# Counting the path columns straight from the state ring, in a time-warping and feed-forward kernel

## The chip, the cores and the metric

The kernel runs on one core of a Trainium2 chip. Times are device microseconds of that core for one execution; a smaller time is better. The profile of one execution shows every engine: PE is TensorE (PEld its weight loads), DVE is VectorE, ACT is ScalarE, POOL is GpSimd, SP is SyncE, which here only issues transfers.

## What is computed

The input is `x` and `ctx`, both 4 x 1024 x 512. First a cross attention by dynamic time warping: for each of the 4 sequences the Euclidean distances D between the rows of `ctx` and the rows of the normalised `x` (1024 x 1024), the warping cost, a walk back along the cheapest path, and a scatter of the context rows along that path.

```python
r = d_ij + jnp.minimum(jnp.minimum(up, left), diag)        # forward, over all cells
choice = jnp.argmin(jnp.stack([cd, cu, cl]))               # backward, from the last cell to the origin
expanded = jnp.zeros((T_large, d)).at[j_idx].add(small[i_idx] * valid)
x = x + expanded
```

Then a feed-forward step on the normalised result: a token shift, three 512 x 512 products, `out = sigmoid(xr W_r) * (relu(xk W_k)^2 W_v)`, and a last addition.

## The kernel before, in words

The forward pass runs on VectorE as a skewed wave: 128 partitions hold 4 sequences x 32 column segments of 32 columns (`W = 32`), and 1120 steps (`NT`) move the wave through all rows. It leaves one choice value for each cell, kept in `choice` and, for all but the last two blocks, in a scratch in memory. A block is 64 steps (`TB`); there are 18 blocks, `k` = 0 to 17, and block 17 has 32 steps.

The backward pass, which is what changes, runs the 1120 steps in reverse. In step `t` VectorE does two instructions: a scan (L1167), which reads one row of `ring` (128 rows, 34 values wide, bf16) and one row of `choice` and writes another row of `ring` through an fp8 view of its high bytes, and a shuffle (L1171), which carries the border value to the next segment. A row of `ring` says for each column whether it lies left of the path, on it, or right of it. Two counts come of each row: the first and the last column of the path in that row.

ScalarE, TensorE and SP follow VectorE block by block, from `k` = 17 down to 0, each in the order of its own instruction list:

- VectorE signals `bwd_block` when a block is done, at the first step of the next one.
- ScalarE copies the block's 64 x 32 high bytes into `hist` as FP16 numbers (L732, signal `hist_ready`).
- TensorE adds the 32 columns: a constant from `beside` (L963) and then 32 matmuls with an identity matrix (L965). Each takes one column of `hist` for all 64 rows, every value twice, so 128 columns of output: row and count interleaved.
- ScalarE rounds the two counts of each row by adding and taking off a large number (L736 to `cmid`, L742 to `cnt`, signal `cnt_rounded`).
- SP writes `cnt` to a scratch in memory, and in blocks 12, 8, 4 and 0 (`STAGE_BLOCK`) reads it back, skewed, into `cun` (L433). In these blocks TensorE turns the gathered counts into path borders (`row_counts`, L934 to L937), between filler matmuls (`busy`, L829).
- In blocks 12 to 1 (`UNIT_AT`) one unit of the scatter is computed as a product with a 0/1 matrix: ScalarE builds its mask from the path borders (L713, L715, L717), TensorE multiplies eight tiles (`early_expand`, L951) and then runs 22 filler matmuls, and ScalarE empties the tiles (L725). GpSimd adds them to memory-loaded `x` by transfers.

VectorE waits for ScalarE in one place of the pass: at the first step of block `k` it waits until the copy of block `k + 2`, whose ring rows it is going to overwrite, is done (L1166). At the end it waits for the last path borders (L1178), copies them (L1181), and the rest of the scatter and the feed-forward part follow.

Of the kernel before, what the change touches and what calls it, by code (L numbers as in the profile page):

```python
# [6 lines left out]
FP16 = mybir.dt.float16  # L7
FP8 = mybir.dt.float8e5
FP8E4 = mybir.dt.float8e4
U8 = mybir.dt.uint8  # L10
FP32R = mybir.dt.float32r
ALU = mybir.AluOpType
ACT = mybir.ActivationFunctionType
# [2 lines left out]
P = 128  # L16
# [13 lines left out]
RR = 8  # L30
BIG = 1e30
GAIN = 2.0**113
INSIDE, BESIDE = 120, 36
SPREAD, DIAG, UP = 2.0**-96, 2.0**-116, 2.0**-100
MAGIC = 12582912.0
NTILE = B * N // P
# [42 lines left out]
def dtw_ffn_kernel(nc, x, ctx_in, w_r, w_k, w_v, mu_r, mu_k, out):  # L79
    with ExitStack() as es:  # L80
# [60 lines left out]
        rrow = sb("rrow", [P, RR, W + 2])  # L141
        mrow = sb("mrow", [P, RR, W + 1])
        padm = sb("padm", [P, NT - N], BF16)
        cmid = sb("cmid", [P, 2, TB])
        cnt = sb("cnt", [P, 2, 2, TB])
        path = sb("path", [P, 2, UC, B])
        etmp = sb("etmp", [P, 4, C])
# [32 lines left out]
        pitch = RING * (W + 2) // 2  # L180
        ring = part(reg_b, 22720, pitch, "p (t w) -> p t w", BF16, t=RING)
        ring_out = part(reg_b, 22720, pitch, "p (t w z) -> p t w z", FP8E4, t=RING, w=W + 2)[:, :, :, 1]
        ring_bytes = part(reg_b, 22720, pitch, "p (t w z) -> p t w z", U8, t=RING, w=W + 2)[:, :, :, 1]

        hist = part(reg_b, 22720 + pitch, W * TB, "p (a t w) -> p a t w", FP16, a=2, w=W)
        beside = part(reg_b, 22720 + pitch + W * TB, TB, "p (t q) -> p t q", FP16, q=2)
        cun = part(reg_b, 27072, 2 * UC * P, "p (q i) -> p q i", q=2)  # L190

        wnat = etmp[:, :, :]
# [57 lines left out]
        w_rest = sem("w_rest")  # L250
        w_split = sem("w_split")
        bwd_block = sem("bwd_block")
        hist_ready = sem("hist_ready")
        cnt_in_psum = sem("cnt_in_psum")
        cnt_taken = sem("cnt_taken")
        cnt_rounded = sem("cnt_rounded")
# [69 lines left out]
        def _(sp):  # L326
# [88 lines left out]
            for k in reversed(range(NBLK)):  # L415
                i = NBLK - 1 - k

                sp.wait_ge(bwd_block, i + 1)
                if k >= 2:
                    load_choice(k - 2)  # L420
                sp.wait_ge(cnt_rounded, i + 1)
                sp.dma_start(cnt_h[:, :, TB * k:TB * k + LEN[k]], cnt[:, k % 2, :, 0:LEN[k]])\
                  .then_inc(cnt_written[k % 2], 16)
                if k in STAGE_BLOCK:
                    stage = STAGE_BLOCK.index(k)
                    sp.wait_ge(cnt_written[1], 16 * (i // 2 + 1))
                    sp.wait_ge(cnt_written[0], 16 * ((i + 1) // 2))
                    if stage:
                        sp.wait_ge(path_in_psum, stage)
                    for b in range(B):  # L430
                        src = bass.AP(cnt_scr.tensor, SEG * b * NT + SKEW * (SEG - 1) + P * STAGES[stage] + 1,
                                      [[NT - SKEW, SEG], [P * NT - 1, 2], [1, P * UC]])
                        sp.dma_start(cun[SEG * b:SEG * b + SEG], src).then_inc(cun_loaded, 16)  # L433
            for g in range(FG):
                sp.wait_ge(y_ready, FT * (g + 1))
# [4 lines left out]
        def _(pool):  # L440
# [50 lines left out]

            pool.wait_ge(turned_in_psum, TURN_X[5] + GT)
            after(pool.memset(part(reg_b, 22720, 2 * pitch), 0.0))
            after(pool.memset(beside[:, :, 1], BESIDE))
            r = NT % RING
            after(pool.memset(ring[:, r, 1:W + 2], GAIN))
            for b in range(B):
                q = ring[SEG * b:SEG * b + SEG, r, W + 1:W + 2]
# [57 lines left out]
        def _(act):  # L556
# [170 lines left out]
            for k in reversed(range(NBLK)):  # L727
                i, at, n = NBLK - 1 - k, TB * (k % 2), LEN[k]
                act.wait_ge(bwd_block, i + 1)
                if i >= 2:  # L730
                    act.wait_ge(cnt_in_psum, i - 1)
                act.activation(hist[:, k % 2, 0:n], ring_bytes[:, at:at + n, 1:W + 1], ACT.Copy).then_inc(hist_ready, 1)  # L732
                act.wait_ge(cnt_in_psum, i + 1)
                if i:
                    act.wait_ge(cnt_rounded, i)
                act.activation(cmid[:, :, 0:n], ps[k % 2][:, 0:2 * n].rearrange("p (t q) -> p q t", q=2), ACT.Identity,  # L736
                               bias=magic[:, 0:1], scale=1.0 / INSIDE).then_inc(cnt_taken, 1)
                if i >= 2:

                    act.wait_ge(cnt_written[k % 2], 16 * (i // 2))  # L740
                act.wait_ge(cnt_taken, i + 1)
                act.activation(cnt[:, k % 2, :, 0:n], cmid[:, :, 0:n], ACT.Identity, bias=magic[:, 1:2])\  # L742
                    .then_inc(cnt_rounded, 1)
                if k in UNIT_AT:
                    u = UNIT_AT[k]
                    if u % B == 0:
                        act.wait_ge(path_in_psum, 1 + u // B)
                        after(act.activation(path[:, :, :, :], ps[4][:, 0:2 * UC * B]
                                             .rearrange("p (q i b) -> p q i b", q=2, i=UC), ACT.Copy))
                        if u:  # L750
                            act.wait_ge(early_in_psum, JT * (u - 1))
                        for step in range(3 * UC):
                            path_part(u, step // 3, step % 3)
                    if u % B < B - 1 and u:
                        act.wait_ge(early_in_psum, JT * u)
                    for m in range(JT):
                        take_early(u, m)
                        if u % B < B - 1 and m < 3 * UC:
                            path_part(u + 1, m // 3, m % 3)
# [64 lines left out]
        def _(pe):  # L824
# [131 lines left out]
            pe.wait_ge(zero_ready, 2)  # L956
            for k in reversed(range(NBLK)):
                i, at, n = NBLK - 1 - k, TB * (k % 2), LEN[k]
                pe.wait_ge(hist_ready, i + 1)
                if i >= 2:  # L960
                    pe.wait_ge(cnt_rounded, i - 1)
                sums = ps[k % 2][:, 0:2 * n].rearrange("p (t q) -> p t q", q=2)
                pe.matmul(sums, identb[:, :], beside[:, 0:n], start=True, stop=False)  # L963
                for j in range(W):
                    last = pe.matmul(sums, identb[:, :], hist[:, k % 2, 0:n, j].unsqueeze(2).broadcast_to([P, n, 2]),  # L965
                                     start=False, stop=(j == W - 1))
                last.then_inc(cnt_in_psum, 1)
                if k in STAGE_BLOCK:
                    busy(18, 5)
                    row_counts(STAGE_BLOCK.index(k))  # L970
                    busy(14, 5)
# [36 lines left out]
                return last  # L1008

            every = slice(None)  # L1010
            pe.wait_ge(cnt_rounded, NBLK)
            pe.wait_ge(early_taken, JT * EARLY)
            pe.wait_ge(path_ready, 1)
            expand(0)
# [35 lines left out]
        def _(dve):  # L1050
# [103 lines left out]
            for t in reversed(range(NT)):  # L1154
# [4 lines left out]
                if i and t % TB == TB - 1:  # L1159
# [1 line left out]
                    if k < NBLK - 2:  # L1161
                        dve.wait_ge(choice_loaded[k % 2], 16 * ((NBLK - 1 - k) // 2))
                    dve.sem_inc(bwd_block, 1)
                if t % TB == TB - 1 and k < NBLK - 2:

                    dve.wait_ge(hist_ready, NBLK - 2 - k)  # L1166
                dve.tensor_tensor_scan(ring_out[:, t % RING, 1:W + 2], choice[:, t % RING, :],  # L1167
                                       ring[:, (t + 1) % RING, 1:W + 2], ring[:, (t + 1) % RING, 0:1],
                                       ALU.max, ALU.mult).then_inc(dve_step, 1)

                dve.stream_shuffle(ring[:, (t - 1) % RING, 0:1], ring[:, (t + 1) % RING, W + 1:W + 2],  # L1171
                                   [SEG - 1] + list(range(SEG - 1))).then_inc(dve_step, 1)
            dve.wait_ge(dve_step, 2 * NT)
            dve.sem_inc(bwd_block, 1)
# [117 lines left out]
```

## Time and profile before

| what | us |
|---|---|
| time, median of 3 runs | 1446.24 (1446.21 to 1446.6) |
| the profiled execution's own time | 1446.21 |
| its span, first to last instruction | 1444.4 |
| VectorE busy | 1272.5 (88%) |
| TensorE busy | 1006.0 (70%) |
| ScalarE busy | 599.0 (41%) |
| GpSimd busy | 182.5 (13%) |

Busy times are sums over the whole span; the phases of the kernel differ much, and an engine's share says nothing of which wait ends last in a phase. The granted clock is that of TensorE, as a share of full speed; records of matmuls overlap, because they are pipelined.

### The profile page before, as it was taken

To read this page: it belongs to the slowest core of one execution; us is meant where nothing else is said; L and a number is where in the kernel's file an instruction comes from. 1 tells how busy PE (TensorE), PEld (TensorE's weight loads), DVE (VectorE), ACT (ScalarE), POOL (GpSimd) and SP (SyncE) were. 2 spreads that over 40 slices of the span, in tenths; PEclk is the share of its full clock that TensorE was granted. 3 is DMA by queue.
4 is the path that set the end of the run, shared out by engine and by line. 5 is a ranking of instruction groups with operands and counts; after the bars stand their busy time and mean duration, and the time that the engine had idled before them with its cause. 6 is when DMAs were issued, how large, how long until landed. Compare 5 with 4: busy or idle time off the path is not lost.

```text
span 1444.4 us, 21230 instructions
## 1 busy us (share of the span) xinstructions
PE 1006.0 (70%) x4591; PEld 689.4 (48%) x4608; DVE 1272.5 (88%) x9613; ACT 599.0 (41%) x899; POOL 182.5 (13%) x192
## 2 busy tenths in 40 slices
PE   6788999872833344323012289799798899999998
PEld 4664333321311111223001256466565788888886
DVE  6589999999999999999999999989792788686673
ACT  4335554423323333111101157375572455555553
POOL 5010000000000000000000001011010334443432
PEclk9889999996966666565555589899899999999999
DMA  8337555645468887448201138679385001010001
GB/s 306 45 41 139 146 133 103 125 74 110 81 146 219 219 219 190 74 74 263 74 18 35 35 81 209 158 159 228 92 191 135 1 29 59 30 59 30 30 17 43
DMA packets 199105, 159.67 MB, mean 111 GB/s; under 512 B 149152, under 2 KB 154272, under 8 KB 195904
## 3 DMA queue, kind: packets, MB, share of 16 engines
q1 hardware_dynamic: 171728, 73.61, 24.5%
q0 software_dynamic: 8048, 42.49, 12.8%
q10 hardware_dynamic: 19200, 42.21, 8.8%
q8 instruction: 37, 0.61, 0.2%
q14 instruction: 92, 0.75, 0.2%
HBM read 80.84 MB, written 52.28 MB: 92 GB/s over the span
## 4 chain that ended last, share of the span: by engine, by line
DVE 52%; PE 30%; ACT 10%; issue 4%; DMA 3%; SPq 0%; POOL 0%; ACTq 0%; POOLq 0%; DVEq 0%
DVE rrow L1130 19%; PE ps L1006 17%; DVE rrow L1126 11%; DVE reg_b L1134 5%; DVE reg_b L1138 5%; DVE reg_b L1167 5%; DVE mrow L1123 4%; DVE reg_b L1171 3%; PE ps L965 3%; PE ps L951 3%; PE ps L988 2%; ACT slot L717 2%; ACT work L715 2%; ACT work L713 2%; PE ps L829 1%
## 5 line engine op out<-in xcount | busy, mean ns | idle before, releaser
L1167 DVE TENSOR_TENSOR_SCAN reg_b<-reg_b 128x33 fp8e4<-128x33 bf16 x1120 | 324.8, 290 | 13.3 <-ACT reg_b L732 11.3
L1130 DVE TENSOR_TENSOR_SCAN rrow<-mrow,rrow,reg_b 128x33 f32<-128x33 f32 x1120 | 320.2, 286 | 0.0
L872 PE MATMUL ps<-reg_a,reg_b 128*128 128x512 f32 x448 | 211.8, 616 | 16.3 <-ACT reg_b L619 15.6
L1123 DVE TENSOR_TENSOR mrow<-rrow 128x32 f32<-128x32 f32 x1120 | 216.1, 193 | 0.6
L1126 DVE STREAM_SHUFFLE rrow<-rrow 128x1 f32<-128x1 f32 x1120 | 169.5, 151 | 0.2 <-issue 0.2
L1171 DVE STREAM_SHUFFLE reg_b<-reg_b 128x1 bf16<-128x1 bf16 x1120 | 169.5, 151 | 0.1
L872 PEld LDWEIGHTS ps<-reg_a,reg_b 128*128 128x128 f32 x448 | 82.7, 195 | 111.3 <-issue 95.2
L632 ACT ACTIVATE reg_b<-reg_b,magic 128x2048 bf16<-128x2048 f16 (+1 forms) x18 | 35.2, 1958 | 222.1 <-DVEq L1122 207.3
L1138 DVE TENSOR_TENSOR reg_b<-mrow,rrow 128x64 fp8e5<-128x64 f32 x560 | 113.3, 202 | 0.0
L1134 DVE TENSOR_TENSOR reg_b<-rrow 128x64 fp8e5<-128x64 f32 x560 | 113.1, 202 | 0.0
L829 PE MATMUL ps<-iota,identw 128*128 128x512 bf16 x421 | 104.5, 407 | 6.7 <-POOL eps L461 5.5
L963 PE MATMUL ps<-reg_b,identb 128*128 128x128 f16 (+1 forms) x18 | 4.4, 243 | 147.3 <-ACT reg_b L732 147.3
L951 PE MATMUL ps<-slot 128*128 128x512 f32 x384 | 98.5, 413 | 9.0 <-ACT slot L717 7.0
L1232 DVE TENSOR_SCALAR etmp<-reg_b,omu 128x256 f32<-128x256 f32 x128 | 40.0, 375 | 64.6 <-ACT reg_b L773 62.0
L511 POOL DMA_DIRECT2D slot<-part_scratch x16 | 15.7, 983 | 624.6 <-DVEq L1141 624.6
L951 PEld LDWEIGHTS ps<-slot 128*128 128x128 f32 x384 | 75.2, 200 | 29.0 <-ACT slot L717 8.5
L835 PE MATMUL ps<-ident,reg_b 128*128 128x128 f32 x240 | 40.6, 324 | 66.1 <-DMA reg_b<-in_ctx 38.9
L904 PE MATMUL ps<-halves,minus 128*128 128x512 f32 x32 | 32.1, 1004 | 69.2 <-ACT halves L677 69.0
L1006 PE MATMUL ps<-xk_high,w_high_part 128*128 128x256 f32 x256 | 73.1, 286 | 3.0 <-POOL xk_low L538 3.0
L963 PEld LDWEIGHTS ps<-reg_b,identb 128*128 128x128 f16 x18 | 1.8, 99 | 153.5 <-ACT reg_b L732 104.9
L829 PEld LDWEIGHTS ps<-iota,identw 128*128 128x128 bf16 x438 | 44.7, 105 | 62.8 <-issue 17.0
L1006 PE MATMUL ps<-xk_low,w_high_part 128*128 128x256 f32 x256 | 73.2, 286 | 0.0
(158 smaller groups left out, 2283.9 us busy)
## 6 DMA issues: line engine op xcount, KB each, us to landing
reg_b<-in_ctx SPq DMA_DIRECT2D x16, 1024.0 KB, 8.9
d_scratch<-reg_b ACTq DMA_DIRECT2D x64, 256.0 KB, 4.8
part_scratch<-halves ACTq DMA_DIRECT2D x32, 512.0 KB, 5.5
slot<-part_scratch POOLq DMA_DIRECT2D x16, 1024.0 KB, 11.1
reg_b<-d_scratch SPq DMA_DIRECT2D x56, 256.0 KB, 7.2
reg_a<-etmp POOLq DMA_DIRECT2D x12, 1024.0 KB, 7.2
reg_a<-reg_b POOLq DMA_DIRECT2D x12, 1024.0 KB, 9.0
choice_scratch<-reg_b ACTq DMA_DIRECT2D x16, 528.0 KB, 5.6
```

Source lines behind the costliest of these rows:

```text
L829: pe.matmul(ps[bank][:, :], identw[:, :], filler, start=True, stop=True)
L872: pe.matmul(ps[q % 4][:, :], ctxT[n % 2][:, k, P * b:P * b + P], xnT[:, k, N * b + C * h:N * b + C * h + C], start=(k == 0), stop=False)
L951: last = pe.matmul(dst, pm[u % 2][:, i, P * m:P * m + P], parts[u % 2][:, i, h], start=(i == 0 and h == 0), stop=(i == UC - 1 and h == 1))
L965: last = pe.matmul(sums, identb[:, :], hist[:, k % 2, 0:n, j].unsqueeze(2).broadcast_to([P, n, 2]), start=False, stop=(j == W - 1))
L1006: last = pe.matmul(dst, a[i][at_a(c)], b[j][at_b(c)], start=((i, j, c) == terms[0]), stop=((i, j, c) == terms[-1]))
L1123: dve.tensor_tensor(mrow[:, r, 0:W], rrow[:, (r - 1) % RR, 1:W + 1], rrow[:, (r - 1) % RR, 0:W], ALU.min).then_inc(dve_step, 1)
L1126: dve.stream_shuffle(rrow[:, (r + 2) % RR, 0:1], rrow[:, (r - 1) % RR, W + 1:W + 2], list(range(1, SEG)) + [0]).then_inc(dve_step, 1)
L1130: dve.tensor_tensor_scan(rrow[:, r, 1:W + 2], mrow[:, r, :], dring[:, k % 2, t % TB, :], rrow[:, r, 0:1], ALU.min, ALU.add).then_inc(dve_s ...
L1134: dve.tensor_tensor(pair_down(raw_up, t - 2), pair(rrow, r - 3, 1, W + 1), pair(rrow, r - 3, 0, W), ALU.is_lt, saturate=False).then_inc(dv ...
L1138: dve.tensor_tensor(pair_down(raw_leaves, t - 3), pair(mrow, r - 3, 0, W), pair(rrow, r - 3, 0, W), ALU.is_le, saturate=False).then_inc(dv ...
L1167: dve.tensor_tensor_scan(ring_out[:, t % RING, 1:W + 2], choice[:, t % RING, :], ring[:, (t + 1) % RING, 1:W + 2], ring[:, (t + 1) % RING, ...
L1171: dve.stream_shuffle(ring[:, (t - 1) % RING, 0:1], ring[:, (t + 1) % RING, W + 1:W + 2], [SEG - 1] + list(range(SEG - 1))).then_inc(dve_st ...
```

## The change

The copy to `hist` and the constant `beside` go. TensorE reads the ring itself: `both` is an FP16 view of two halves, `ring` and a new `left` of the same shape, and `left` holds, for each row, the sign of the ring row below it. One half gives the one count, the other half the other. Of every block, for 64 rows:

- ScalarE computes `left` with `Sign` (in even blocks as two instructions, since the row below row 0 is row 127) and signals `left_ready`.
- TensorE does 32 matmuls of 128 columns, each on one column of both halves (`both[:, :, at:at + n, 1 + j]`), so rows 34 values apart, the halves one after the other. Then it waits for the end of its own sums and signals `ring_free`.
- ScalarE rounds only the first count (`cmid`, 64 columns) and copies the second from PSUM; `cnt_rounded` counts two for each block.
- The ring is written one row lower (step `t` reads row `t` and writes row `t - 1`), so the gather's offsets change by one.
- VectorE no longer waits for the copy at the first step of a block. It waits for `ring_free` of block `k + 1` at step `t % 64 == 3` of block `k`, that is ahead of its last four steps.

```diff
-INSIDE, BESIDE = 120, 36
+INSIDE = 2.0**15
...
-        hist = part(reg_b, 22720 + pitch, W * TB, "p (a t w) -> p a t w", FP16, a=2, w=W)
-        beside = part(reg_b, 22720 + pitch + W * TB, TB, "p (t q) -> p t q", FP16, q=2)
+        both = part(reg_b, 22720, 2 * pitch, "p (q t w) -> p q t w", FP16, q=2, t=RING)
+        left = both[:, 1]
...
-                sp.wait_ge(cnt_rounded, i + 1)
+                sp.wait_ge(cnt_rounded, 2 * (i + 1))
...
-                        src = bass.AP(cnt_scr.tensor, SEG * b * NT + SKEW * (SEG - 1) + P * STAGES[stage] + 1,
-                                      [[NT - SKEW, SEG], [P * NT - 1, 2], [1, P * UC]])
+                        src = bass.AP(cnt_scr.tensor, SEG * b * NT + SKEW * (SEG - 1) + P * STAGES[stage],
+                                      [[NT - SKEW, SEG], [P * NT, 2], [1, P * UC]])
...
-            after(pool.memset(beside[:, :, 1], BESIDE))
-            r = NT % RING
+            r = (NT - 1) % RING
...
-                act.activation(hist[:, k % 2, 0:n], ring_bytes[:, at:at + n, 1:W + 1], ACT.Copy).then_inc(hist_ready, 1)
+                if k % 2:
+                    act.activation(left[:, at:at + n, 1:W + 1], ring[:, at - 1:at - 1 + n, 1:W + 1], ACT.Sign)\
+                       .then_inc(left_ready, 1)
+                else:
+                    act.activation(left[:, 0:1, 1:W + 1], ring[:, RING - 1:RING, 1:W + 1], ACT.Sign)
+                    act.activation(left[:, 1:n, 1:W + 1], ring[:, 0:n - 1, 1:W + 1], ACT.Sign).then_inc(left_ready, 1)
                 act.wait_ge(cnt_in_psum, i + 1)
                 if i:
-                    act.wait_ge(cnt_rounded, i)
-                act.activation(cmid[:, :, 0:n], ps[k % 2][:, 0:2 * n].rearrange("p (t q) -> p q t", q=2), ACT.Identity,
-                               bias=magic[:, 0:1], scale=1.0 / INSIDE).then_inc(cnt_taken, 1)
+                    act.wait_ge(cnt_rounded, 2 * i)
+                act.activation(cmid[:, 0:n], ps[k % 2][:, 0:n], ACT.Identity, bias=magic[:, 0:1], scale=1.0 / INSIDE)\
+                   .then_inc(cnt_taken, 1)
                 if i >= 2:
                     act.wait_ge(cnt_written[k % 2], 16 * (i // 2))
+                act.activation(cnt[:, k % 2, 1, 0:n], ps[k % 2][:, n:2 * n], ACT.Copy).then_inc(cnt_rounded, 1)
                 act.wait_ge(cnt_taken, i + 1)
-                act.activation(cnt[:, k % 2, :, 0:n], cmid[:, :, 0:n], ACT.Identity, bias=magic[:, 1:2])\
-                    .then_inc(cnt_rounded, 1)
+                act.activation(cnt[:, k % 2, 0, 0:n], cmid[:, 0:n], ACT.Identity, bias=magic[:, 1:2])\
+                   .then_inc(cnt_rounded, 1)
...
-                pe.wait_ge(hist_ready, i + 1)
+                pe.wait_ge(left_ready, i + 1)
                 if i >= 2:
-                    pe.wait_ge(cnt_rounded, i - 1)
-                sums = ps[k % 2][:, 0:2 * n].rearrange("p (t q) -> p t q", q=2)
-                pe.matmul(sums, identb[:, :], beside[:, 0:n], start=True, stop=False)
+                    pe.wait_ge(cnt_rounded, 2 * (i - 1))
                 for j in range(W):
-                    last = pe.matmul(sums, identb[:, :], hist[:, k % 2, 0:n, j].unsqueeze(2).broadcast_to([P, n, 2]),
-                                     start=False, stop=(j == W - 1))
+                    last = pe.matmul(ps[k % 2][:, 0:2 * n].rearrange("p (q t) -> p q t", q=2), identb[:, :],
+                                     both[:, :, at:at + n, 1 + j], start=(j == 0), stop=(j == W - 1))
                 last.then_inc(cnt_in_psum, 1)
+                pe.wait_ge(cnt_in_psum, i + 1)
+                pe.sem_inc(ring_free, 1)
...
-                if t % TB == TB - 1 and k < NBLK - 2:
-                    dve.wait_ge(hist_ready, NBLK - 2 - k)
-                dve.tensor_tensor_scan(ring_out[:, t % RING, 1:W + 2], choice[:, t % RING, :],
-                                       ring[:, (t + 1) % RING, 1:W + 2], ring[:, (t + 1) % RING, 0:1],
+                if t % TB == 3 and k < NBLK - 1:
+                    dve.wait_ge(ring_free, NBLK - 1 - k)
+                dve.tensor_tensor_scan(ring_out[:, (t - 1) % RING, 1:W + 2], choice[:, t % RING, :],
+                                       ring[:, t % RING, 1:W + 2], ring[:, t % RING, 0:1],
                                        ALU.max, ALU.mult).then_inc(dve_step, 1)
-                dve.stream_shuffle(ring[:, (t - 1) % RING, 0:1], ring[:, (t + 1) % RING, W + 1:W + 2],
+                dve.stream_shuffle(ring[:, (t - 2) % RING, 0:1], ring[:, t % RING, W + 1:W + 2],
                                    [SEG - 1] + list(range(SEG - 1))).then_inc(dve_step, 1)
```

## Rows read from the trace of the kernel before

**Rows 1.** The page's part 1: busy us (share of the span) xinstructions of each engine.

```profile
PE 1006.0 (70%) x4591; PEld 689.4 (48%) x4608; DVE 1272.5 (88%) x9613; ACT 599.0 (41%) x899; POOL 182.5 (13%) x192
```

**Rows 2.** Line L1167: durations in ns (min/median/max), first and last start in us.

```profile
L1167 DVE TENSOR_TENSOR_SCAN reg_b<-reg_b x1120: 279/290/295, 707.1 to 1084.7; 128x33 fp8e4<-128x33 bf16 x187
```

**Rows 3.** Waits of DVE, 740 to 1260 us: total us, times, longest us.

```profile
DVE reg_b L1167 <- ACT reg_b L732: 11.3, 2, 7.2
```

**Rows 4.** Timeline of DVE, 1084 to 1112 us: start, duration, instruction, [idle before <-releaser].

```profile
1110.51 0.17 DVE L1181 COPY path<-ps 128x16 f32<-128x16 f32 x1 [25.41 <-PE ps L934]
```

**Rows 5.** Timeline of ACT, 700 to 1130 us.

```profile
721.14 0.35 ACT L742 ACTIVATE cnt<-cmid,magic 128x64 f32<-128x64 f32 x1
...
780.34 1.91 ACT L732 ACTIVATE reg_b<-reg_b 128x2048 f16<-128x2048 uint8 x1 [14.27 <-DVEq L1163]
...
822.21 1.91 ACT L732 ACTIVATE reg_b<-reg_b 128x2048 f16<-128x2048 uint8 x1 [14.27 <-DVEq L1163]
...
838.01 0.18 ACT L748 ACTIVATE path<-ps 128x16 f32<-128x16 f32 x1 [9.15 <-PE ps L937]
...
858.48 1.91 ACT L732 ACTIVATE reg_b<-reg_b 128x2048 f16<-128x2048 uint8 x1
...
877.03 1.91 ACT L732 ACTIVATE reg_b<-reg_b 128x2048 f16<-128x2048 uint8 x1
882.80 0.37 ACT L736 ACTIVATE cmid<-ps,magic 128x128 f32<-128x128 f32 x1 [3.86 <-PE ps L965]
883.26 0.40 ACT L742 ACTIVATE cnt<-cmid,magic 128x128 f32<-128x128 f32 x1
...
894.78 1.91 ACT L732 ACTIVATE reg_b<-reg_b 128x2048 f16<-128x2048 uint8 x1
...
908.31 1.90 ACT L732 ACTIVATE reg_b<-reg_b 128x2048 f16<-128x2048 uint8 x1
...
950.52 1.91 ACT L732 ACTIVATE reg_b<-reg_b 128x2048 f16<-128x2048 uint8 x1
...
1000.42 1.90 ACT L732 ACTIVATE reg_b<-reg_b 128x2048 f16<-128x2048 uint8 x1
...
1041.37 1.91 ACT L732 ACTIVATE reg_b<-reg_b 128x2048 f16<-128x2048 uint8 x1
```

**Rows 6.** Timeline of ACT, 1071 to 1130 us.

```profile
1091.30 1.90 ACT L732 ACTIVATE reg_b<-reg_b 128x2048 f16<-128x2048 uint8 x1
```

**Rows 7.** Groups of ACT by line, 822 to 1100 us: busy us, mean ns | idle before.

```profile
L736 ACT ACTIVATE cmid<-ps,magic 128x128 f32<-128x128 f32 x13 | 4.8, 367 | 56.5 <-PE ps L965 56.5
```

**Rows 8.** Timeline of PE, 700 to 1130 us; a row merges several.

```profile
718.76 1.99 PE L965 MATMUL ps<-reg_b,identb 128*128 128x64 f16 x32
...
740.52 3.71 PE L965 MATMUL ps<-reg_b,identb 128*128 128x128 f16 x32
...
879.07 3.70 PE L965 MATMUL ps<-reg_b,identb 128*128 128x128 f16 x32
882.52 6.61 PE L951 MATMUL ps<-slot 128*128 128x512 f32 x28
...
890.73 4.70 PE L829 MATMUL ps<-iota,identw 128*128 128x512 bf16 x21
...
912.38 0.22 PE L963 MATMUL ps<-reg_b,identb 128*128 128x128 f16 x1
```

**Rows 9.** Windows of PE: stretch, its length, PE busy (matmuls), granted clock.

```profile
742.00:744.00 2.00, 2.00 (x21) 0.50 0.00 0
879.20:882.20 3.00, 3.00 (x30) 1.00 0.92 183
```

**Rows 10.** Groups of PE by line and shape, 700 to 1110 us.

```profile
L965 PE MATMUL ps<-reg_b,identb 128*128 128x128 f16 x544 | 63.0, 288 | 0.0
...
L965 PE MATMUL ps<-reg_b,identb 128*128 128x64 f16 x32 | 2.0, 234 | 0.0
```

**Rows 11.** Groups of ACT by line and shape: loads of function tables.

```profile
L790 ACT ACT_TABLE_LOAD x15 | 19.2, 1283 | 0.3
```

## What was predicted

> **What bounds the kernel now.** I read the page's busy times first: VectorE works 88% of the span, so the natural guess is that VectorE sets the time everywhere [rows 1]. The change touches only the backward pass over the alignment, which runs from 707.1 us on [rows 2], so the question is what sets the time there. VectorE's 1120 scans and 1120 shuffles fill nearly all of it, and its waits say little: 11.3 us at line L1167 for ScalarE's history copy, in two pieces of 4.1 and 7.2 us, and then 25.4 us at L1181 for the path [rows 3, 4]. That last wait is the key. VectorE starts its last scan at 1084.7 us [rows 2] and then idles 25.41 us, until 1110.51 [rows 4], when TensorE delivers the last path counts. So the pass doesn't end with VectorE.
>
> ScalarE's rows show where the lead changes hands. The copies of L732 start 20.93 us apart at first (780.34, then two blocks on 822.21), each after idle time ended by VectorE: that is VectorE's pace, 64 steps to a block. The copy at 822.21 (block 12) is the last that waits for VectorE. Those at 858.48, 877.03, 908.31, 950.52, 1000.42, 1041.37 and 1091.30 follow ScalarE's own previous instruction with no idle time [rows 5, 6]. From 822.21 to 1091.30 twelve blocks take 269.1 us, where VectorE alone would need 12 x 20.93 = 251.2. So from block 12 on, a serial loop sets the time: ScalarE copies the block's bytes (1.91 us), TensorE sums 32 columns of them (ScalarE idles 3.86 us for that), ScalarE rounds, then empties eight expansion tiles and builds the next masks, and only then takes the next block. Its waits bear it out: over these 13 blocks ScalarE idled 56.5 us ahead of L736 for the sums of L965 [rows 7]. Whatever is added to copy, sums or rounding in any of these 13 blocks is paid in full, and VectorE's new wait is paid only if it becomes later than this loop.
>
> **The sums, the part that decides.** Before, 33 matmuls a block: one constant and 32 of 128 columns, whose moving operand takes 64 places, 64 bytes apart, each read twice in a row. After, 32 matmuls of 128 columns, whose moving operand takes 128 different places, 68 bytes apart, each read once. Array work per matmul stays 128 columns, so the question is whether the price follows the columns or the places.
>
> The rows of L965 say that the array is not what limits it. In blocks at granted clock 0.50 (1.2 GHz) 32 of them take 3.71 us, at 1.00 (2.4 GHz) 3.70 us [rows 8, 9]. With 0.288 us for the last one, they start (3.70 - 0.288)/31 = 0.110 us apart at either clock. The fillers of L829, whose operand is contiguous, take 4.70/21 = 0.224 us for 512 columns at full clock, or 0.056 for 128 [rows 8]: half. Something in the scattered read limits it. The 64-column form of the first block starts (1.99 - 0.234)/31 = 0.0566 us apart [rows 8, 10]: fixed part 0.003 us, and 0.0535 us for each 32 places (64 columns). By columns the new form costs 0.110 us, by places 0.0566 + 3 x 0.0535 = 0.217 us. These are the two ends.
>
> I take the upper one. The one thing that slows this operand against a contiguous one is that it goes to another place, and if each new place costs 0.0535/32 = 1.67 ns, the contiguous f32 stream of L951 (6.61/28 = 0.236 us for 512 columns, or four columns of 16 bytes in 1.84 ns) [rows 8] is explained by the same supply: one small piece of memory per 1.7 to 1.8 ns, used four times there, twice in the sums before, once in the sums after. A price by columns needs instead that a second read of the same place costs as much as a new place.
>
> The Trainium skill, page "SBUF — State Buffer", section "Specifications (TRN2)", speaks against this change: memory is read in lines of 16 bytes, and at least two accesses to a line are needed for full rate. [...]
>
> So per block: 32 x (0.217 - 0.110) = 3.4 us more, less 0.1 for the constant's matmul: +3.3 us. Over the 13 blocks 12 to 0: **+43 us**. By the lower end: 13 x -0.1 = -1.3 us.
>
> **The other parts on the loop.** TensorE now waits for its own sums before it goes on, to release VectorE (the new ring_free). Before, the first expansion matmul started at 882.52, 0.28 us ahead of the rounding at 882.80 [rows 5, 8]; after, it starts behind it. The first expansion tile ends ScalarE's wait, so this is paid in the nine blocks that have an expansion and no row counts (11, 10, 9, 7, 6, 5, 3, 2, 1): I take 0.28 plus some wake-up, 0.35 us each, +3.2 us (ends 0 and 0.5 each, 0 to 4.5 us).
>
> The copy to FP16 becomes a Sign over as many elements: 1.91 us again. Even blocks split it in two; the small one is bounded by 0 and by the 0.18 us of a 16-column copy [rows 5], of which I take 0.13. In blocks 8, 4 and 0 TensorE is still at its fillers when the copy is done (copy 908.31 + 1.9 = 910.2, sums from 912.38) [rows 5, 8], so it is hidden; without that cover it would cost 3 x 0.13 more. Blocks 12, 10, 6 and 2 pay: +0.5 us. Rounding was two instructions of 128 columns, 0.86 us from 882.80 to 883.66; now three of 64 columns, of up to 0.35 us each [rows 5], partly overlapped: 0.8 us, nothing. The gathers and writes of the count scratch keep sizes and counts. GpSimd drops one memset long before. VectorE's scans and shuffles keep shape and number.
>
> **VectorE's new wait.** Before, block k began only when the copy of block k+2 was done. After, step 61 of 64 in block k waits until the sums of block k+1 are done: a deadline nearly a block earlier, and with the sums in it. I walk it. ScalarE comes to a block at the old interval [rows 5] plus 3.3 and the small terms: block 11 at 861.9, 10 at 884.1, 9 at 905.7, 8 at 922.9; the sums are ready 1.9 + 7.2 us after each (871.0, 893.2, 914.8). VectorE starts block 10 at 822.2 + 20.9 = 843.1 and stands at step 61 after 60 x 0.327 = 19.6 us, at 862.7; it goes on at 871.0 (a stall of 8.3) and ends block 10 at 872.3. Block 9: at the wait at 891.9, on at 893.2, end 894.5; block 8: 914.1, 914.8, end 916.1. The next groups go alike: about 21 us in block 6, 20 in block 2, 0.5 to 1.5 in the others: **about 55 us of idle time in place of 11.3**. Queued behind it are four steps (1.3 us) and the signal for ScalarE's next Sign and SP's load of the next choices. ScalarE reaches that Sign much later: block 8 is the closest case, 922.9 against 916.1 (6.8 us; blocks 4 and 0 the same). So I cost this wait at nothing; with the lower price of the sums the margin shrinks to 1.3 us, still positive.
>
> Sum: 43.1 + 3.2 + 0.5 = +46.8 us. The profiled execution's own time is 1446.21 us (span 1444.4 and 1.8 around it), the median of the runs 1446.24: **1493 us**.
>
> **Rivals.**
> - *The sums are priced by columns.* Then 0.110 us stays: -1.3 + 3.2 + 0.5 = +2.4 us, 1448.6. For it: the pace is 0.83 ns a column in both forms of L965, exactly as good a fit. Against: that the second read of one place must cost as much as the first.
> - *The repeat itself is what costs (the other side).* If reading one element twice in a row is the slow thing, and plain steps run like the fillers, 32 matmuls take 32 x 0.056 instead of 33 x 0.110: -1.8 us a block. Then VectorE takes the lead back at blocks 8, 4 and 0. Block 8 is signalled at 822.2 + 4 x 20.93 = 905.9; the sums of block 7, ready near 950.1, hold block 6 to 951.4, and two blocks on block 4 ends at 993.3; the sums of block 3 at 1036.3 hold block 2 to 1037.6, and block 0 ends at 1079.5, where its copy began at 1091.30 before: -11.8, and -1.8 for the last sums, 1432.6. It decides once a matmul costs under 0.10 us. For it: the only slow rows are the only ones with a repeat. Against: these are also the only ones that are scattered.
> - *Sign has no place in the function table in use.* Each load takes 1.28 us [rows 11], two a block if Sign and the other functions evict each other: 13 x 2.6 = 33 us on top of 2.4, 1482. For it: no Sign runs before. Against: Copy, Identity, Abs and Relu alternate in these blocks with no load. The Trainium skill, page "ScalarE: Activation LUTs", section "Table sets: the hidden batching unit", says cheap functions sit in every set; that Sign is one of them no run here shows yet.
> - *A place costs more when it is read once, or 68 bytes on*: 0.25 us a matmul gives 13 x 32 x 0.033 = 14 us more, 1507.
>
> **How the numbers follow.** Forecast 0.62, priced by columns 0.20, repeat 0.07, table 0.04, dearer 0.07. Its own range is 1488 to 1498 (drain ends, and the overlap of the rounding). The range of 8 in 10 must reach to the column price: 1446 to 1498, leaving out the repeat and the dearer case. A change under 0.2% (2.9 us) can't be told from none here. The column case at +2.4 lies near that bound: 0.13 of its 0.20 goes to "same", 0.06 to "slower", 0.01 to "faster". So faster 0.08, same 0.13, slower 0.79.
>
> **What would show it.** The summing matmuls about 0.217 us apart in every full block, at either clock, and 32 of them in about 7 us; ScalarE's idle time ahead of L736's successor near 100 us over the 13 blocks; VectorE's idle time on the new wait near 55 us, the longest near 21; no table loads between 707 and 1085 us; the path copy of VectorE near 1157 instead of 1110.5. A spacing of 0.110 makes the main term wrong; a Sign that starts right after a VectorE signal in blocks 8, 4 or 0 makes the hidden wait wrong.

## The result, and the profile after

| | us | against before |
|---|---|---|
| before, median of 4 runs | 1446.22 (1444.0 to 1446.6) | |
| after, median of 4 runs | 1491.13 (1490.98 to 1492.65) | 1.0316, interval 1.0299 to 1.0334 |
| after, the profiled execution | 1489.5, span 1487.8 | |

The change costs 45 us, 3.2%; 1493 was predicted. The total came out near the forecast, but not term by term, as the rows show.

TensorE's timeline of the kernel after (start, duration, instruction, [idle before <-releaser]; L963 are the sums, L951 the expansion tiles; the first row is an early block, the others are block 10):

```profile
740.13 7.41 PE L963 MATMUL ps<-reg_b,identb 128*128 128x128 f16 x32 [18.01 <-ACT reg_b L731]
...
884.97 7.41 PE L963 MATMUL ps<-reg_b,identb 128*128 128x128 f16 x32 [1.04 <-ACT reg_b L731]
892.69 9.87 PE L951 MATMUL ps<-slot 128*128 128x512 f32 x32 [0.30 <-PE ps L963]
```

The 32 sums of a block take 7.41 us where they took 3.70 [rows 8]. With 0.406 us for the last, they start (7.41 - 0.406)/31 = 0.226 us apart, in the early blocks, where the granted clock is 0.50 all through, as in the later ones.

ScalarE's timeline after, for block 10 and then the rounding and the path borders of block 8:

```profile
882.91 0.24 ACT L730 ACTIVATE reg_b<-reg_b 128x32 f16<-128x32 bf16 x1
883.03 1.89 ACT L731 ACTIVATE reg_b<-reg_b 128x2016 f16<-128x2016 bf16 x1
892.42 0.31 ACT L735 ACTIVATE cmid<-ps,magic 128x64 f32<-128x64 f32 x1 [7.50 <-PE ps L963]
...
892.77 0.35 ACT L742 ACTIVATE cnt<-cmid,magic 128x64 f32<-128x64 f32 x1
894.85 0.60 ACT L719 ACTIVATE etmp<-ps 128x512 f32<-128x512 f32 x1 [1.74 <-PE ps L951]
...
936.31 0.31 ACT L735 ACTIVATE cmid<-ps,magic 128x64 f32<-128x64 f32 x1 [9.53 <-PE ps L963]
...
945.36 0.18 ACT L748 ACTIVATE path<-ps 128x16 f32<-128x16 f32 x1 [8.35 <-PE ps L937]
```

Three things are to be seen. ScalarE waits 7.50 us for the sums, 3.86 before [rows 5]. It waits another 1.74 us for the first expansion tile, which comes 2.43 us after the rounding began; in block 10 of the kernel before it was 1.01 us. And in block 8 the borders come 945.36 - 936.31 = 9.05 us after the rounding; before, 14.74 us (916.17 to 930.91).

The prediction cost VectorE's new wait at nothing. ScalarE's waits from block 12 on, and its Sign of block 8, the closest case, bear that out:

```profile
ACT reg_b L730 <- DVEq L1163: 11.0, 1, 11.0
```

```profile
924.79 0.23 ACT L730 ACTIVATE reg_b<-reg_b 128x32 f16<-128x32 bf16 x1
```

The one wait for VectorE is that of block 12, which was there before the change too. The Sign of block 8 starts with no idle time.

The windows of the kernel after (length, then busy times of PE, PEld, DVE, ACT and POOL, granted clock, DMA share) over the sums of block 10 and over the first tiles behind them:

```profile
884.90:892.40 7.50, 7.41 (x32) 3.75 (x32) 5.76 (x54) 0.02 (x1) 0.24 (x1) 0.67 1.04 224
892.70:896.00 3.30, 3.30 (x8) 2.62 (x9) 3.20 (x31) 1.56 (x5) 0.00 (x0) 0.50 0.65 176
```

TensorE's clock falls to 0.50 (1.2 GHz) in the course of the sums, and the expansion starts at the low level; so it is in all nine blocks that go from the rounding straight to an expansion. Before, it was 1.00 in block 10, in the sums [rows 9] and behind them:

```profile
882.50:886.00 3.50, 3.50 (x18) 2.93 (x16) 3.27 (x31) 2.92 (x6) 0.00 (x0) 1.00 0.92 180
```

But in three of the nine blocks, 11, 7 and 2, it fell in the kernel before too. The window over the later half of the sums of block 11, before:

```profile
862.40:864.10 1.70, 1.70 (x18) 1.70 (x15) 1.65 (x16) 0.00 (x0) 0.00 (x0) 0.50 1.12 226
```

In these three blocks the first tile came 1.81 to 1.89 us after the rounding, in the other six 0.98 to 1.01.

The chain that ended last shows the write of the counts ahead of the gather of block 8, first after and then before:

```profile
937.03 2.96 DMA count_scratch<-cnt
```

```profile
917.06 6.86 DMA count_scratch<-cnt
```

Behind the gather come the row counts of that block on TensorE. Their first row in its timeline, first after and then before:

```profile
943.37 0.39 PE L936 MATMUL ps<-nbsel,reg_b 128*128 128x4 f32 x2 [1.84 <-DMA reg_b<-count_scratch]
```

```profile
927.29 0.59 PE L936 MATMUL ps<-nbsel,reg_b 128*128 128x4 f32 x2 [7.27 <-DMA reg_b<-count_scratch]
```

The windows over these row counts, in the same order:

```profile
943.40:945.30 1.90, 1.90 (x17) 1.88 (x18) 1.90 (x19) 0.00 (x0) 0.00 (x0) 1.00 0.66 247
```

```profile
927.30:930.60 3.30, 3.30 (x16) 3.30 (x17) 3.12 (x28) 0.00 (x0) 0.00 (x0) 0.50 0.52 166
```

Before, TensorE had idled 7.27 us for the gather and ran its row counts at 0.50; after, it had idled 1.84 us and ran them at 1.00. From the end of the gather to the borders this takes 2.0 us instead of 3.7.

VectorE's waits after (total, times, longest), against [rows 3], and its copy of the path borders, against [rows 4]:

```profile
DVE reg_b L1167 <- PEq L967: 53.7, 9, 17.8
```

```profile
1154.41 0.17 DVE L1181 COPY path<-ps 128x16 f32<-128x16 f32 x1 [26.73 <-PE ps L934]
```

VectorE idles 53.7 us on the new wait, and still the pass doesn't end with VectorE: it waits 26.73 us for the borders at the end, a little longer than the 25.41 before.

Adding up ScalarE's timelines over blocks 12 to 0 gives where the 44.1 us between the copy of block 12 and the path borders went (332.4 against 288.3):

| part of the loop | before | after | difference |
|---|---|---|---|
| copy and sums, 13 blocks | 81.3 | 129.1 | +47.8 |
| rounding to first tile, 9 blocks | 11.5 | 21.8 | +10.3 |
| rounding to first tile or to the end, blocks 12, 8, 4, 0 | 76.3 | 60.9 | -15.4 |
| first tile to next copy, 12 blocks | 119.1 | 120.6 | +1.5 |

### The profile page after: what moved, and what is told of

It reads as the page before. It is cut to its first block, busy times and chain, and to the rows that moved or that the text cites. A ratio compares the mean times of both kernels' runs of the same rounds, so it can differ in the third digit from the quotient of the medians.

```text
span 1487.8 us, 21239 instructions
## 1 busy us (share of the span) xinstructions
PE 1085.4 (73%) x4573; PEld 705.7 (47%) x4590; DVE 1273.2 (86%) x9613; ACT 598.6 (40%) x926; POOL 181.9 (12%) x191
## 4 chain that ended last, share of the span: by engine, by line
DVE 51%; PE 33%; ACT 10%; issue 4%; DMA 1%; SPq 0%; POOL 0%; ACTq 0%; POOLq 0%; DVEq 0%
DVE rrow L1130 18%; PE ps L1006 16%; DVE rrow L1126 10%; PE ps L963 6%; DVE reg_b L1134 4%; DVE reg_b L1138 4%; DVE reg_b L1167 4%; DVE mrow L1123 4%; PE ps L951 4%; DVE reg_b L1171 3%; PE ps L988 2%; ACT slot L711 2%; ACT work L707 2%; ACT work L709 2%; PE ps L829 1%
## 5 line engine op out<-in xcount | busy, mean ns | idle before, releaser
L1167 DVE TENSOR_TENSOR_SCAN reg_b<-reg_b 128x33 fp8e4<-128x33 bf16 x1120 | 324.8, 290 | 55.8 <-PEq L967 53.7
L963 PE MATMUL ps<-reg_b,identb 128*128 128x128 f16 (+1 forms) x576 | 129.8, 399 | 130.9 <-ACT reg_b L727 82.8
L963 PEld LDWEIGHTS ps<-reg_b,identb 128*128 128x128 f16 x576 | 67.8, 120 | 192.0 <-issue 51.1
L951 PE MATMUL ps<-slot 128*128 128x512 f32 x384 | 112.3, 460 | 12.3 <-ACT slot L711 9.6
L951 PEld LDWEIGHTS ps<-slot 128*128 128x128 f32 x384 | 86.9, 230 | 38.6 <-ACT slot L711 11.1
```

Of the source, the lines that this page charges most:

```text
L951: last = pe.matmul(dst, pm[u % 2][:, i, P * m:P * m + P], parts[u % 2][:, i, h], start=(i == 0 and h == 0), stop=(i == UC - 1 and h == 1))
L963: last = pe.matmul(ps[k % 2][:, 0:2 * n].rearrange("p (q t) -> p q t", q=2), identb[:, :], both[:, :, at:at + n, 1 + j], start=(j == 0), s ...
L1167: dve.tensor_tensor_scan(ring_out[:, (t - 1) % RING, 1:W + 2], choice[:, t % RING, :], ring[:, t % RING, 1:W + 2], ring[:, t % RING, 0:1], ...
```

## The experiments

Each ratio is against runs of the kernel before on the same chip. Four kernels leave a part of the result out, as their expectations say: one value read twice, side by side, every place once, and small adding transfers.

| kernel | us | ratio | interval |
|---|---|---|---|
| after, one value read twice | 1455.0 | 1.0070 | 1.0049 to 1.0091 |
| after, side by side | 1432.3 | 0.9914 | 0.9893 to 0.9935 |
| after, no wait on TensorE | 1481.3 | 1.0262 | 1.0239 to 1.0284 |
| before, every place once | 1450.9 | 1.0046 | 1.0028 to 1.0064 |
| before, sums done twice | 1476.1 | 1.0206 | 1.0183 to 1.0228 |
| before, small adding transfers | 1427.5 | 0.9872 | 0.9852 to 0.9893 |
| before, copy turned by reading | 1454.3 | 1.0077 | 1.0048 to 1.0106 |
| before, copy turned by writing | 1520.6 | 1.0511 | 1.0485 to 1.0537 |
| before, transfers behind three gathers | 1436.9 | 0.9948 | 0.9931 to 0.9966 |
| after, value and sign side by side | 1456.8 | 1.0084 | 1.0068 to 1.0100 |
| the same, transfers behind the gathers | 1451.5 | 1.0049 | 1.0032 to 1.0067 |
| before, transfers behind two gathers | 1432.8 | 0.9922 | 0.9902 to 0.9941 |

### What a sum costs: four kernels

After, one value read twice:

```diff
-  both[:, :, at:at + n, 1 + j]
+  both[:, 0, at:at + n, 1 + j].unsqueeze(2).broadcast_to([P, n, 2])
```

> The changed kernel, except that each summing matmul reads one column of the ring half alone, every value twice in a row: 64 places, still 68 bytes apart, 128 columns (the second count is thereby left out). Theory, a price for each new place: matmuls 0.110 to 0.113 us apart instead of 0.226, ScalarE's idle time ahead of the rounding 3.9 us a block instead of 7.5, TensorE's clock high again behind the sums; time about 1449 us (1491 - 13 x 3.65 for the sums - some 10 for the first tiles + some 15 that the count gathers give back), range 1443 to 1455. Rival, the distance of 68 bytes or the place in the ring makes a read dear, not the number of places: still 0.22 us apart and 1491 us.

Its sums of block 10, in TensorE's timeline:

```profile
878.94 3.79 PE L963 MATMUL ps<-reg_b,identb 128*128 128x128 f16 x32 [1.42 <-ACT reg_b L731]
```

(3.79 - 0.29)/31 = 0.113 us: the pitch of 68 bytes adds 0.003 to the 0.110 of before; halving the number of places halves the price. The time, 1455.0, is at the upper end of what was expected. The clock behind the sums, expected to be high, was low in five of the nine blocks; the first tiles came 1.5 to 2.4 us after the rounding, and from rounding to borders blocks 8 and 4 were back at 14.7 and 14.6 us.

After, side by side:

```diff
-  both[:, :, at:at + n, 1 + j]
+  flat[:, lo:lo + 2 * n]          # lo = at * (W + 2) + n * j
```

> The changed kernel, except that each summing matmul reads 128 values that lie side by side (the counts are thereby left out: it adds up the wrong values). Theory, a price for each new place: 0.056 us apart at the high clock and 0.107 at the low one, the sums 2 to 3.7 us a block, and VectorE the bound in blocks 8, 4 and 0; time 1430 to 1442 us. Rival, these matmuls are slow because each loads its weights anew and waits for a fresh operand, wherever it lies: 0.11 us apart or more, time 1446 or more.

```profile
877.44 1.96 PE L965 MATMUL ps<-reg_b,identb 128*128 128x128 f16 x32 [1.41 <-ACT reg_b L732]
```

(1.96 - 0.22)/31 = 0.056 us at the high clock and 0.107 in the blocks at the low clock, as expected; 1432.3 us. ScalarE's Signs of blocks 8, 4 and 0 now waited 4.5, 2.0 and 2.0 us for VectorE, also as expected. The array and the weight loads allow the pace of 0.056; the scattered operand takes it away.

Before, every place once, half as many columns:

```diff
-  last = pe.matmul(sums, identb[:, :], hist[:, k % 2, 0:n, j].unsqueeze(2).broadcast_to([P, n, 2]), ...)
+  last = pe.matmul(ps[k % 2][:, 0:n], identb[:, :], hist[:, k % 2, 0:n, j], ...)
```

> The kernel before, except that each summing matmul reads its 64 places once instead of twice, so 64 columns instead of 128 (the sums for half of the output columns are thereby left out). Theory, a price for each new place: still 0.110 us apart, time 1446 us, within 3. Rival, a price for each column: 0.057 us apart, the sums 1.7 us a block shorter, VectorE the bound in blocks 8, 4 and 0, time about 1433.

Its sums of block 10, and the window behind them:

```profile
874.59 3.70 PE L965 MATMUL ps<-reg_b,identb 128*128 128x64 f16 x32
```

```profile
878.40:881.00 2.60, 2.60 (x7) 2.01 (x7) 2.60 (x25) 1.58 (x4) 0.00 (x0) 0.50 1.00 156
```

Half the columns at the same 64 places cost the same 3.70 us. This is the plainest of the four: the price follows the places, 0.110/64 = 1.72 ns each, and a second column from the same place is free. The rival price by columns falls. The time, 1450.9, lies 2 us above its mark (1446, within 3): the clock was 0.50 behind these sums, and the first tile came 1.8 to 1.9 us after the rounding in all nine blocks.

After, value and sign side by side, with TensorE's wait also gone:

```diff
-        ring = part(reg_b, 22720, pitch, "p (t w) -> p t w", BF16, t=RING)
+        ring = part(reg_b, 22720, 2 * pitch, "p (t w q) -> p t w q", BF16, q=2, t=RING)[:, :, :, 0]
...
-        both = part(reg_b, 22720, 2 * pitch, "p (q t w) -> p q t w", FP16, q=2, t=RING)
-        left = both[:, 1]
+        both = part(reg_b, 22720, 2 * pitch, "p (t w q) -> p t w q", FP16, q=2, t=RING)
+        left = both[:, :, :, 1]
...
-  both[:, :, at:at + n, 1 + j]
+  both[:, at:at + n, 1 + j, :]
```

> The changed kernel with each ring value and its sign side by side in one word, so that the two counts read 64 places of two neighbours, and VectorE waiting for the sums' own signal; same result. Theory, a price for each place, and two different neighbours are one place: matmuls 0.110 to 0.113 us apart, time 1442 to 1450, that is like the kernel before. Rival, only reading the very same value again was free: 0.22 us apart, 1481. Other rival, VectorE's scans slow down on values 4 bytes apart: blocks longer than 20.93 us and over 1460.

The Sign and the sums of block 10:

```profile
876.92 2.57 ACT L731 ACTIVATE reg_b<-reg_b 128x2016 f16<-128x2016 bf16 x1
```

```profile
879.55 4.09 PE L963 MATMUL ps<-reg_b,identb 128*128 128x128 f16 x32 [2.11 <-ACT reg_b L731]
```

The sums start 0.123 us apart, near the 0.113 of one value read twice: two different neighbours are nearly one place. How far apart two values may lie and still count as one, these runs don't show. VectorE's blocks stay at 20.96 us. But the expected 1442 to 1450 was missed: Sign on values 4 bytes apart takes 2.57 us where it took 1.89. Laid out that way the change loses most of its cost, and is still 0.8% slower than before.

### Is the loop serial, and what lowers the clock

Before, sums done twice:

```diff
+  for again in range(2):
       pe.matmul(sums, identb[:, :], beside[:, 0:n], start=True, stop=False)
       ...
```

> The kernel before, with the 33 summing matmuls of a block run twice over (the same result): 3.64 us more of the same kind of read in each block, and nothing else of the change. Theory, 13 blocks lie in a serial loop that pays them in full, less what the count gathers give back because their transfers were late anyway: 47 - 15 = 32 us more, 1478, if the clock stays high; up to 1490 if a longer run of such reads lets the clock fall, so that the first tiles come later as well. Rival, VectorE's earlier deadline made the change slow, not the sums: under 1455.

The windows over the double sums of block 10 and behind them:

```profile
882.90:890.00 7.10, 7.10 (x67) 7.10 (x67) 6.87 (x65) 0.00 (x0) 0.25 (x1) 1.00 1.03 211
890.30:893.00 2.70, 2.70 (x13) 2.24 (x12) 2.70 (x27) 2.44 (x5) 0.00 (x0) 1.00 0.74 227
```

31.8 us were added, 32 expected, with VectorE's old deadline, without Sign and without TensorE's wait. So longer sums alone, with nothing else of the change, cost 32 of the 45 us. These sums were as long as those of the kernel after (7.45 to 7.5 us of ScalarE's wait), yet the clock was at 1.00 behind them and the first tile came 1.00 us after the rounding, in all nine blocks; in the sums of blocks 11, 7 and 3 it had fallen for a time and was back before their end. So the length of the stretch alone doesn't leave the clock low. The number of columns for each place isn't the whole rule either: with one column the clock was low behind the sums in all nine blocks (after, after without the wait, every place once), with two in three of nine (before), in five (one value read twice) and in none here. What decides it stays open.

After, no wait on TensorE:

```diff
-                pe.wait_ge(cnt_in_psum, i + 1)
-                pe.sem_inc(ring_free, 1)
...
-                    dve.wait_ge(ring_free, NBLK - 1 - k)
+                    dve.wait_ge(cnt_in_psum, NBLK - 1 - k)
```

> The changed kernel, except that TensorE doesn't wait for the end of its sums: VectorE waits for the signal of the last summing matmul itself. Theory of the prediction, TensorE's own wait delays the first expansion tile: the gap from rounding to first tile falls from 2.43 us by 0.3 to 0.6 us in nine blocks, time 1486 to 1488. Rival, the gap is long because TensorE's clock is low behind the long sums: it stays above 2.2 us, time 1490 to 1491.

```profile
889.07 0.31 ACT L735 ACTIVATE cmid<-ps,magic 128x64 f32<-128x64 f32 x1 [7.51 <-PE ps L963]
...
890.86 0.60 ACT L719 ACTIVATE etmp<-ps 128x512 f32<-128x512 f32 x1 [1.09 <-PE ps L951]
```

The first tile comes 1.79 us after the rounding instead of 2.43, and 1.01 before: TensorE's own wait costs 0.64 us a block, and what is left is there with the clock at 0.50. Both theories hold a part, and the time, 1481.3, lies below the ranges of both. The ratio falls from 1.0316 to 1.0262, some 8 us; nine blocks give 5.8. From rounding to borders blocks 12, 8 and 4 are 0.5 to 0.8 us shorter as well: in block 12 the filler matmuls ahead of the row counts start earlier, in blocks 8 and 4 the write of the counts was 0.7 and 0.8 us shorter, for a reason that these runs don't show.

### Where 15 us came back

Before, small adding transfers:

```diff
-  pool.dma_start(acc[:, tile + 4 * h:tile + 4 * h + 4], estage[h],
+  pool.dma_start(acc[:, tile + 4 * h:tile + 4 * h + 4, 0:C // 8], estage[h][:, :, 0:C // 8],
```

> The kernel before, except that GpSimd's adding transfers carry an eighth of their columns (the rest of the scatter's early part is thereby left out). Theory, in blocks 8, 4 and 0 the count write stands behind these transfers: from rounding to path borders 9 and 8.5 us instead of 14.7 and 13.2, and some 4 us less at the end, time 1428 to 1436. Rival, the gather is shorter in the changed kernel for another reason (TensorE's clock in the row counts): 1443 to 1446.

Rounding and path borders of block 8:

```profile
913.70 0.37 ACT L736 ACTIVATE cmid<-ps,magic 128x128 f32<-128x128 f32 x1 [5.96 <-PE ps L965]
...
922.09 0.18 ACT L748 ACTIVATE path<-ps 128x16 f32<-128x16 f32 x1 [7.52 <-PE ps L937]
```

8.39 us instead of 14.74, 7.90 in block 4 instead of 13.19, 4.3 less at the end, and 1427.5 us, just under the range. The write of the counts in block 8 took 1.65 us instead of 6.86. So before, it stood behind GpSimd's 1 MB adding transfers, and in the kernel after the longer sums let these finish first, or nearly so.

The rival, TensorE's clock in the row counts, holds a part too. From rounding to borders the kernel after is 16.7 us shorter over blocks 12, 8, 4 and 0: 10.1 of it are the writes of blocks 8, 4 and 0, and 5.5 are row counts at 1.00 instead of 0.50. In blocks 8, 4 and 0 the second goes with the first, as TensorE idles less ahead of its row counts: in block 8 it idled 7.27 us before, 2.15 with small transfers, and the clock was 0.50 and 0.82. In block 12, where no adding transfer is under way, only the clock is left, 1.5 us. From the borders to the first tile 1.3 us were lost again, which leaves the 15.4 of the table: so much of the 48 us of longer sums was not paid.

Before, transfers behind the gathers, which does the same without leaving work out:

```diff
+                if u >= B and u % B == 0:
+                    pool.wait_ge(cun_loaded, 16 * B * (u // B + 1))
                 if u >= 1:
                     load_parts(u + 1)
...
+                if u % B == B - 1:
+                    pool.wait_ge(cun_loaded, 16 * B * (u // B + 2))
```

> The kernel before, and only GpSimd's order changed: around blocks 8, 4 and 0 its adding transfers and its next load of parts wait until the gathered counts have landed; same result. Theory, the count gathers stood behind these transfers: from rounding to path borders 8.5 us instead of 14.7 and 13.2, the time near that of the kernel with small transfers, 1427 to 1434. Rival, the moved transfers are late for the next unit, whose tiles wait for them: 1438 or more.

It came in at 1436.9, short of the mark. The pass did end 20 us earlier, at 1090.02, but behind it VectorE waited for the held transfers:

```profile
1102.43 1.29 DVE L1209 TENSOR_TENSOR reg_a<-reg_a,ps 128x512 f32<-128x512 f32 x2 [7.86 <-DMA reg_a<-reg_b]
```

Neither of the two theories had this: late for the end, not for the next unit. With the last unit left out of the rule (`u % B == B - 1 and u < EARLY - 1`), so that two gathers are kept clear:

> As the kernel before with late transfers, but the last unit's adding transfers aren't held back for block 0's gather; same result. Theory, holding them back made VectorE wait 7.9 us for them after the pass and saved only 4.2 us of the gather: the path borders 4.2 us later, that wait gone, 3 to 4 us faster than with all three held back, 1431 to 1434. Rival, the wait after the pass is set by other work: 1437 to 1441.

```profile
912.65 0.37 ACT L740 ACTIVATE cmid<-ps,magic 128x128 f32<-128x128 f32 x1 [5.96 <-PE ps L969]
...
920.79 0.18 ACT L752 ACTIVATE path<-ps 128x16 f32<-128x16 f32 x1 [7.28 <-PE ps L941]
```

1432.8 us: the wait of 7.86 is gone, and this kernel is faster than the one before, by 0.8%, and than the one after.

Both repairs on the changed kernel:

> Both together: values and signs side by side, VectorE waiting for the sums' own signal, and GpSimd's transfers behind the count gathers; same result. Theory, the two repairs touch different parts and add up: 1426 to 1436, the best of all or level with the kernel before with late transfers alone. Rival, with the gathers short VectorE is the bound and the earlier deadline is paid: 3 us or more above the kernel before with late transfers.

1451.5, so they didn't add up as expected. The borders came 18 us earlier than without late transfers (1103.66 against 1121.67), but the same wait of 7.9 us at the end was there. The kernel before with late transfers reached that point 13.6 us sooner (1090.02). Of these, 11.6 are copy and sums: 6.8 us instead of 5.8 in ten blocks, 8.2 instead of 7.9 in blocks 8, 4 and 0. The rival's number came true, but not its cause: from block 11 on ScalarE never waited for VectorE.

### Turning the copy: two kernels

Before, `hist` laid out column by column, so that TensorE reads 64 values side by side; the turn is done by ScalarE's reading, or by its writing:

```diff
-  act.activation(hist[:, k % 2, 0:n], ring_bytes[:, at:at + n, 1:W + 1], ACT.Copy)
+  act.activation(hist[:, k % 2, :, 0:n], ring_bytes[:, at:at + n, 1:W + 1].rearrange("p t w -> p w t"), ACT.Copy)
```

> The kernel before, with the history copy turned on the way: ScalarE reads column by column (34 values apart) and writes side by side, so each summing matmul reads 64 values side by side, twice over; same result. Theory, a price for each new place on TensorE and none on ScalarE: sums 0.056 us apart at the high clock, 1.8 us less a block, VectorE the bound in blocks 8, 4 and 0, time 1430 to 1438. Rival, ScalarE pays for places as well: the copy takes 3.5 us or more instead of 1.9 and takes the gain away, 1443 to 1450.

> As the turned copy, but ScalarE reads row by row as before and writes 64 values apart; same result. Theory, no price on ScalarE's writes: time 1430 to 1438. Rival, ScalarE pays for places as well when it writes: copy 3.5 us or more, 1443 to 1450.

```profile
875.53 3.83 ACT L732 ACTIVATE reg_b<-reg_b 128x2048 f16<-128x2048 uint8 x1
```

```profile
891.78 9.32 ACT L732 ACTIVATE reg_b<-reg_b 128x2048 f16<-128x2048 uint8 x1
```

The same copy took 1.91 us before [rows 5]. Read 68 bytes apart it takes 3.83, written 128 bytes apart 9.32. Here the rivals hold: the places are paid on ScalarE instead, and by writing far more dearly; both times, 1454.3 and 1520.6, lie even above the rivals' 1443 to 1450. The sums gained only where the clock was high (2.1 to 2.3 us in blocks 9, 8, 4, 1 and 0); at the low clock they stayed at 0.107 us apart. The 64 values of the second expectation are 128 bytes.

## Why the prediction was right, and where it was not

- **Who sets the time.** Right: ScalarE's loop from block 12 on. Sums done twice raised the time by what the loop pays, and VectorE's 53.7 us of new idle time (55 forecast, longest 17.8 against 21) cost nothing: from block 11 on ScalarE never waited for VectorE, and the borders come 26.73 us after VectorE is done.
- **The price of the sums.** Right in kind, a little low: 0.226 us a matmul against 0.217, and with the copy +47.8 us over 13 blocks where 43.1 and 0.5 were taken. Places set it, as four kernels show. The rivals by columns and by repeat fall: a repeat is free (0.110 for 64 columns and for 128 from 64 places). The dearer case, 0.25, falls by the 0.226. No function table was loaded in the pass, so that rival falls too. The Trainium skill, page "SBUF — State Buffer", section "Specifications (TRN2)", says that at least two accesses to a line are needed for full rate, and that each step to a new line costs extra. The trace agrees in direction: one access for each place gave 0.226 us, side by side 0.056. But two for each place gave 0.110 to 0.113, so at the high clock two accesses were not yet full rate here.
- **The first tile.** The step "0.35 us each, +3.2 us" missed: +10.3 us. TensorE's own wait is 0.64 us a block, 5.8 in all. The other 4.5, left without that wait, go with a thing that the prediction didn't think of: the clock behind the sums was low in nine blocks of nine, where it had been low in three.
- **The gathers.** The step "the gathers and writes of the count scratch keep sizes and counts" took it that they keep their times. This part gave back 15.4 us. In blocks 8, 4 and 0 the writes had been late behind other transfers, and the row counts behind them ran at the low clock; in block 12 it was only the clock of the row counts. The row that would have told of the writes is the 6.86 us in the chain before, against 2.40 in block 12, where no adding transfer is under way.
- **The sum.** 46.8 forecast, 44.1 in the loop. The nearness is partly luck: +4.2 for copy and sums, +7.1 for the first tiles and +1.5 behind them were missed on one side, 15.4 on the other.

## What to carry to other kernels

Count the separate places that a matmul's moving operand reads, not only its columns: here each cost 1.7 to 1.8 ns at either clock, whether one column or the same value twice was fed from it. Before removing a copy that lays data out, price the reads of those who then take the raw layout, on every engine. And where a chain ends in a small transfer, look at what large transfers stand ahead of it: here that was worth more than any change to the counting that kept the result.

## What the runs showed of the hardware that was not expected

- ScalarE pays for scattered operands too: 2048 values in 1.91 us row by row, 3.83 read 68 bytes apart, 9.32 written 128 bytes apart, and 2016 values read and written 4 bytes apart in 2.57 instead of 1.89.
- TensorE's granted clock fell to 0.50 in sums that left TensorE with no idle time in the profile: behind them it was low in nine blocks of nine when each place fed one column, in three of nine with two columns to a place (before), and in none with two columns and twice as many matmuls. What decides this the runs don't settle.
- A 64 KB write took 6.86 us behind 1 MB adding transfers, and 1.65 us in the same block when these were held back.
